# Another order of the query tiles, and y stores and reloads on ScalarE's DMA queue

**Profile.** The page is one execution under the profiler, slowest core; times in us unless marked ns, Lnnn a source line. Parts: engine busy times, 40 slices in busy tenths (PEclk is TensorE's granted clock), DMA queues, the critical chain, the costliest instruction groups (busy, mean ns, idle before and its releaser), DMA issues.

```text
span 1863.6 us, 27209 instructions; the slowest of 8 cores (1857.8 to 1863.6 us)
## 1 busy us (share of the span) xinstructions
PE 1749.6 (94%) x8491; PEld 788.0 (42%) x8491; DVE 959.1 (51%) x1751; ACT 654.5 (35%) x841; POOL 328.8 (18%) x958
## 2 busy tenths in 40 slices
PE   3698889999999899999999999969999999999995
PEld 1243334444444344444444444434444444444442
DVE  2526665555532255555565655546566655444343
ACT  3232323333322234333433444324434334343321
POOL 1332111111100011221121112212222212111111
PEclk9899999999999999999999999989999999999998
DMA  9868879887631336555555554785544544533422
GB/s 301 237 179 220 184 199 221 199 172 156 136 102 40 62 91 148 121 115 140 129 123 120 148 126 106 169 259 140 111 134 114 128 116 126 116 79 83 95 63 62
DMA packets 355871, 259.49 MB, mean 139 GB/s; under 512 B 280449, under 2 KB 313601, under 8 KB 351634
## 3 DMA queue, kind: packets, MB, share of 16 engines
q1 hardware_dynamic: 316034, 215.29, 48.7%
q10 hardware_dynamic: 39696, 42.47, 7.6%
HBM read 122.44 MB, written 67.11 MB: 102 GB/s over the span
## 4 chain that ended last, share of the span: by engine, by line
PE 86%; DVE 4%; issue 3%; DMA 3%; POOL 2%; ACTq 1%; ACT 1%; SPq 0%; DVEq 0%; POOLq 0%
PE O L395 24%; PE S L376 23%; PE F L417 11%; PE S L310 10%; PE F L343 6%; PE O L343 5%; PE F L421 2%; PE X L407 2%; DMA h2T<-h 1%; DMA wst<-wq 1%; PE F L329 1%; PE O L329 1%; ACTq L787 1%; ACTq L607 1%; DVE fq L514 0%
## 5 line engine op out<-in xcount | busy, mean ns | idle before, releaser
L395 PE MATMUL O<-V,PT 128*128 128x512 bf16 x2112 | 468.6, 380 | 4.0 <-DVE xr L582 4.0
L376 PE MATMUL S<-hT,Gq 128*128 128x512 bf16 (+3 forms) x2304 | 466.9, 361 | 2.4 <-ACT SA L702 2.4
L702 ACT ACTIVATE SA<-S,cq 128x512 f32<-128x512 f32 (+3 forms) x288 | 185.1, 650 | 403.8 <-PE S L376 403.7
L376 PEld LDWEIGHTS S<-hT,Gq 128*128 128x128 bf16 x2304 | 221.2, 98 | 248.1 <-issue 3.3
L395 PEld LDWEIGHTS O<-V,PT 128*128 128x128 bf16 x2112 | 202.0, 98 | 265.9 <-issue 32.6
L310 PE MATMUL S<-hT,M 128*128 128x512 bf16 x1024 | 238.0, 387 | 22.9 <-ACT Gst L670 21.9
L417 PE MATMUL F<-W,h2T 128*128 128x512 bf16 x1024 | 238.8, 388 | 8.0 <-DVE xr L599 7.9
L556 DVE TENSOR_REDUCE st<-SA 128x1 f32<-128x512 f32 (+3 forms) x288 | 175.2, 634 | 72.0 <-ACT SA L702 64.7
L655 ACT ACTIVATE h<-xr,stA 128x1024 bf16<-128x1024 f32 x60 | 74.4, 1240 | 284.8 <-DVE junk L489 231.9
L310 PEld LDWEIGHTS S<-hT,M 128*128 128x128 bf16 x1024 | 101.2, 99 | 149.0 <-issue 33.7
L711 ACT ACTIVATE P<-SA,st 128x896 bf16<-128x896 f32 (+15 forms) x104 | 142.3, 1369 | 50.5 <-DVE st L565 50.4
(11 more groups left out here) (114 smaller groups left out, 1244.8 us busy)
## 6 DMA issues: line engine op xcount, KB each, us to landing
xr<-x SPq DMA_DIRECT2D x128, 512.0 KB, 5.4
y<-xr SPq DMA_DIRECT2D x64, 512.0 KB, 2.7
g_scr<-Gst ACTq DMA_DIRECT2D x64, 256.0 KB, 4.8
Gq<-g_scr SPq DMA_DIRECT2D x64, 256.0 KB, 3.6
h_scr<-hT SPq DMA_DIRECT2D x8, 1024.0 KB, 8.5
v_scr<-V ACTq DMA_DIRECT2D x8, 1024.0 KB, 9.1
hT<-h_scr SPq DMA_DIRECT2D x8, 1024.0 KB, 8.3
V<-v_scr SPq DMA_DIRECT2D x8, 1024.0 KB, 10.6
```

What stands on the lines that cost most here:

```text
L376: mm = t.matmul(out=SR[(j + 2) % 3][:, 0:wd], lhsT=Gq[:, (i % 3) * 1024 + dc * 128:(i % 3) * 1024 + (dc + 1) * 128], rhs=hT[:, sl * 4096 + ...
L395: mm = t.matmul(out=O[:, hh * 512:(hh + 1) * 512], lhsT=PT[:, (i % 2) * 4096 + blk * 128:(i % 2) * 4096 + (blk + 1) * 128], rhs=V[:, sl * ...
L702: s.activation(out=SA[:, c * 512:c * 512 + wd], in_=SR[(j + 2) % 3][:, 0:wd], func=AF.Abs, bias=cq[:, seq * 32 + tile:seq * 32 + tile + 1] ...
```

**Old kernel.**

- Median of 3 runs: 1865.41 us (1864.26 to 1867.07)
- Profiled execution: 1865.12 us, span of the slowest core 1863.6 us
- TensorE (PE) busy: 1749.6 us, 94%
- VectorE (DVE), ScalarE (ACT), GpSimd (POOL) busy: 51%, 35%, 18%
- hT and V reloads: 8 and 8, 1024 KB each, median 8.3 and 10.6 us to landing
- y stores: 64, 512 KB each, median 2.7 us to landing

**Reference program.**

```python
h = layernorm(x)
q, k, v = h @ Wq.T + bq, h @ Wk.T + bk, h @ Wv.T + bv
w = softmax(where(causal, abs(q @ k.T / 32), -inf))   # scores * sign(scores)
x = x + layernorm((w @ v) @ Wo.T + bo)
h = layernorm(x)
w4 = clip(round(kernel / scale), -8, 7) * scale       # scale = max|kernel| / 7
x = x + layernorm(h @ w4 + bias + (h @ a) @ b)
```

**Change tried.**

`BORD` takes another order. The loop issues the y store from ScalarE, right after the activation that finishes y. The reloads move to ScalarE as well: `RELOAD` gives each a step of its own (8, 16, 24, 30, 32, 33, 34 and 35 for slots 7 down to 0; before it was 5, 13, 21, 29 and four times 31), and it is issued after the first score chunk of the next tile. The first load of G waits for the groups of G that its tiles need.

```diff
-BORD = [(0, 31)] + [(0, t) for k in range(15) for t in (30 - k, k)] + [(0, 15)]
-BORD += [(1, t) for t in (11, 10, 9, 8, 15, 14, 13, 12, 16, 7, 17, 6, 18, 5, 19, 4, 20, 3, 21, 2, 22, 1, 23, 24, 25, 26, 27, 28,
-                          29, 30, 31, 0)]
+BORD = [(0, t) for t in (19, 31, 10, 30, 4, 29, 5, 28, 6, 27, 7, 26, 8, 25, 9, 24, 11, 23, 12, 22, 13, 21, 14, 20, 0, 18, 1, 17,
+                         2, 16, 3, 15)]
+BORD += [(1, t) for t in (11, 10, 9, 8, 15, 14, 13, 12, 16, 0, 17, 1, 18, 2, 19, 3, 20, 4, 21, 5, 22, 6, 23, 7, 24, 25, 26, 27,
+                          28, 29, 30, 31)]
...
+RELOAD = {}
+for _g in range(7, -1, -1):
+    RELOAD[max([LAST[_g] + 1] + [_i + 1 for _i in RELOAD])] = _g
...
                     for c in range(min(5, NCH[i + 1])):
                         scores_abs(s, i + 1, c)
+                        if c == 0 and i in RELOAD:
+                            reload(s, RELOAD[i])
...
                     s.activation(out=xs(i - 2), in_=xs(i - 2), func=AF.Identity, bias=sB(i - 2, 52),
                                  scale=1.0).then_inc(y_d, 1)
+                    seq, tile = BORD[i - 2]
+                    s.wait_ge(y_d, i - 1)
+                    s.dma_start(out=y_out[seq, tile * 128:(tile + 1) * 128, :], in_=xs(i - 2)).then_inc(y_st[(i - 2) % 4], 16)
+
+        def reload(s, sl):
+            s.wait_ge(pv_d, LAST[sl] + 1)
+            s.wait_ge(hs_st[7 - sl], 16)
+            s.wait_ge(vs_st[7 - sl], 16)
+            s.dma_start(out=hT[:, sl * 4096:(sl + 1) * 4096], in_=h_scr[7 - sl]).then_inc(hl_ld[sl], 16)
+            s.dma_start(out=V[:, sl * 4096:(sl + 1) * 4096], in_=v_scr[7 - sl]).then_inc(vl_ld[sl], 16)
...
-                sp.wait_ge(gst_st[k], 16 * 9)
+                sp.wait_ge(gst_st[k], 16 * max(stored(0), stored(1)))
...
-                if 0 <= i - 2 < NB:
-                    j = i - 2
-                    seq, tile = BORD[j]
-                    sp.wait_ge(y_d, j + 1)
-                    sp.dma_start(out=y_out[seq, tile * 128:(tile + 1) * 128, :], in_=xs(j)).then_inc(y_st[j % 4], 16)
-                for sl in [g for g in range(7, -1, -1) if LAST[g] == i]:
-                    sp.wait_ge(pv_d, i + 1)
-                    sp.wait_ge(hs_st[7 - sl], 16)
-                    sp.wait_ge(vs_st[7 - sl], 16)
-                    sp.dma_start(out=hT[:, sl * 4096:(sl + 1) * 4096], in_=h_scr[7 - sl]).then_inc(hl_ld[sl], 16)
-                    sp.dma_start(out=V[:, sl * 4096:(sl + 1) * 4096], in_=v_scr[7 - sl]).then_inc(vl_ld[sl], 16)
...
+        def stored(i):
+
+            seq, tile = BORD[i]
+            return AORD.index((seq, tile // 4)) + 1
```

**Forecast.** TensorE, busy 94% of the span, was taken as the bound, so only its idle stretches could pay: 16 plus 1.5, 5 and 4 us sum to 26.5 us, giving 1839 us, between 1832 and 1850; faster by over 0.2% 0.94.

**Effect.** New time over old: 0.9854, so faster.

The changed kernel takes 1838.48 us (median of 4 runs, 1837.17 to 1881.19) against 1865.01 us before: the ratio is 0.9854, 95% interval 0.9837 to 0.9871, or 26.5 us less. One execution of the changed kernel here and some of every kernel in the experiments, the one before included, were lengthened by 15 us and more on cores that had a lower granted clock, and the medians of the experiments are over the executions without such a core.

What follows compares the result with a forecast made beforehand.

Steps and rivals of the forecast that it cites:

- crossing: From first sequence to second: spread reloads on another queue remove TensorE's wait, 16 us, plus 1.5 us for the FFN's clock.
- start: Start of the attention stage: a shorter first tile and no one-block tile after a large one cut waits, 5 us.
- tail: End of the span: with the largest tile last, the second h2T wait goes; tiny tile's work moves ahead; 4 us.
- The way to the slower side: Reloads on ACT's queue hold up ScalarE, score evacuations stop: 25 us lost, 9 gained, 1881 us; slower given 0.03.

**Why the prediction was right, and where its terms were off.**

The main cause of the measured gain is that the reloads of hT and V for the second sequence are no longer issued four groups at once. With nothing changed but one group (2 MB) per tile, in the queue where they had always been, the kernel took 1848.1 us against 1864.3, 16.2 us less. The rest is the order of the query tiles, which alone took 1852.5 us, 11.8 us less; the first sequence's order alone gave 8.2 us. Both together, without any move to ScalarE's queue, took 1837.5 us; the whole change takes 1838.5.

**The time: right.** 1839 us was predicted, from 1865 less three terms (crossing 17.5, start 5, tail 4), and 1838.48 us was measured. That it comes within a microsecond is luck: the start was taken 3 to 4 us too small, and the tail, with what it costs the second sequence, 0.4 to 3.6 us too large.

**The crossing, right in size.** The prediction took 17.5 us for it, from a wait of TensorE of 15.94 us and an FFN of 5.14 instead of 3.7 us at the lower clock. In the two traces the same two steps of the loop take 46.42 us before and 28.49 us after, 17.9 us less, and by itself the spreading gave 16.2 us. The 15.94 us were the longest wait of the eight cores (11.8 us on the shortest), so on the other cores these steps gained 14.1 to 17.4 us. That single reloads would cost no wait, as the earlier ones did, held on all cores of the changed kernel.

**The crossing, not by the queue.** The prediction gave two reasons in one breath, one group per tile and another queue, and read the transpose's 18.89 us as standing behind the reloads in one queue. Only the first reason holds. The four groups together on ScalarE's queue left a wait of 11.3 to 14.3 us on every core and took 1865.6 us, as much as before; spread out on SyncE's queue they cost nothing. The mechanism is the amount. Four groups are eight loads of 1024 KB, 8.39 MB. With them on ScalarE's queue the DMA engines were busy all of 15 us and moved 347 GB/s, at which 8.39 MB are 24 us (an estimate); the slowest reload took 25.4 us and the h2T transpose 22.3 us to land. In the changed kernel TensorE comes to a transpose's result 8.6 us after its issue (1207.67 to 1216.29 us) and in the next tile 7.8 us; the longest h2T transpose behind single groups took 7.2 us on any core, with the reloads on SyncE's queue and in the changed kernel alike, and no wait for h2T is left at the crossing; 22.3 us do not fit. The Trainium skill has the part on the queues in "DMA: Bandwidth & Descriptors", section "Issuing engines are not separate DMA queues": transfers started by different engines run on the same 16 DMA engines, and starting them from several engines only saves issue time. The trace with the four groups on ScalarE's queue agrees: 17.80 us for a transpose whose queue held no reload.

**The start, too small: 5 us predicted, 8.2 to 9.2 measured.** With the first sequence's order alone the kernel was 8.2 us faster, and in the two traces its stretch is 9.19 us shorter: 5.6 us less idle (12.66 to 7.05) and 3.6 us less busy (607.60 to 604.02, the same matmuls). The term counted two waits, 4.0 and 2.4 us, and left out a third in the same list, 2.3 us of an FFN beside the one-block tile, and above all what the waits cost behind them: in the kernel before, the values behind the 4.0 us (mean granted clock 0.89) and the FFN behind the 2.3 us (0.68) ran long. From its timeline:

```profile
634.27 15.23 PE L395 MATMUL O<-V,PT 128*128 128x512 bf16 x62 [3.95 <-DVE xr L582]
...
671.37 5.30 PE L417 MATMUL F<-W,h2T 128*128 128x512 bf16 x16 [2.33 <-DVE xr L599]
```

At the full clock the same sixteen FFN matmuls take 3.63 us, and 62 values matmuls 13.56 us: 3.3 us of the 3.6. The prediction had put this price on the crossing (1.5 us) and not on the start. Moving the tiny tiles beside middle ones did not free them: the waits of the FFN that were at the start stand at the end of the sequence now (4.4 us from 680 to 1180 us against 2.4), but there the FFN behind the longest, 2.32 us, kept the full clock (3.61 us).

**The tail, right in itself, and in part given back before it: 4 us predicted, 0.4 to 3.6 measured.** From the end of the values of the largest tile to the end of the span 28.4 us were predicted in place of 37.8; it is 27.75 us (1808.15 to 1835.9). But the prediction charged only the tiny tile's own 5.4 us for moving ahead. The stretch from the crossing to the tail grew by 9.53 us: about 5.6 us for that tile's matmuls (0.54 scores, 4.64 FFN, 0.45 values), 2.3 us more idle (3.39 to 5.71) and about 1.6 us of busy time at the lower clock. As a one-block tile among middle ones it leaves TensorE so little work between two FFNs that the second waits 2.33 us for VectorE to clear F. So tail and second sequence together gave 0.6 us between the slowest cores of the two traces. Against the median of the kernel before over its cores they gave 0.4 to 0.7 us on the five cores of the changed kernel where the FFN behind that wait ran at the lower clock (5.30 us), and about 2.5 us on the three where it kept the full clock (3.61 us). By the runs, the order of both sequences gave 3.6 us more than that of the first alone, each against its own kernel before (11.8 and 8.2 us), or 2.5 us by the two medians, which are from different chips.

**The way to the slower side did not come.** The prediction's fear was that reloads issued by ScalarE hold up its score activations. In the changed kernel an issue of a reload took it 0.33 to 0.48 us. With the four groups together an issue took up to 1.56 us and the eight of them kept ScalarE 5.2 us from its next score activation, but TensorE did not wait for it. What remains open is the opposite question, whether the other queue does harm: with the old order and spread reloads on ScalarE's queue the kernel took 1851.3 us, 3.2 more than with SyncE's. In its profiled execution three cores waited 2.5 to 12.7 us for PT, whose transposes landed there after 12.9 to 22.2 us with only single groups under way (at most 5.7 us with SyncE's queue); the amount does not explain that, and its cause stays open. With the new order the two queues give the same time within 1 us (1837.5 on SyncE's and 1838.5 on ScalarE's, beside 1863.2 and 1865.0 of the kernel before). The y stores on ScalarE's queue were not tried alone; by the same comparison they bring nothing that shows.

**What to carry to other kernels.**

When small transfers on the critical path are late behind large ones, first cut the large ones into pieces that fit the slack of a small one; moving them whole to another engine's queue left the time as it was here. A wait of TensorE can cost more than itself, since the work behind it may run at the lower clock: the waits of 15.9 and 4.0 us here did, and one of 2.3 us did on some cores and not on others, so give such a price a range. A tile with almost no work cost a wait at each place where it stood here, so moving it shifts the wait; price it at its new place too.

**What was not expected of the hardware.**

That a second queue gave the transposes no share of the DMA engines worth having: with 8.39 MB issued on ScalarE's queue, an h2T transpose issued on SyncE's 3.4 us after the last of them landed after 22.3 us, about when that last reload did (at 1239.5 and 1239.2 us), against 24.4 us with everything in one queue. And that the same wait of 2.3 us, in one execution, was followed by an FFN of 5.30 us on five cores and of 3.61 us on three.
